# Turning part of the probabilities and of h by VectorE blocks and DRAM in an eight-core graph attention kernel

### What is the reference?

```python
# x (64, 256, 512) f32, adj (256, 256) of 0 and 1, 8 heads of 64
h = relu(layernorm(x))
q, k, v = h @ Wq + bq, h @ Wk + bk, h @ Wv + bv
scores = einsum('bqhd,bkhd->bhqk', q, k) / 8 + (1 - adj) * -1e9
attn = softmax(scores)
x = x + einsum('bhqk,bkhd->bqhd', attn, v) @ Wo + bo
h = relu(layernorm(x))
out = x + einsum('nm,bmd->bnd', adj, h) @ W1 + bias
```

### Which lines change?

The probabilities of steps 12, 16, 20 and 24 (first pair of batches 3 to 6) are no longer turned by TensorE. VectorE turns their 32x32 blocks (`blocks_of`), four transfers write them to DRAM in the order of the result, one transfer reads them back, and ScalarE and VectorE make the high and low parts from SBUF. h of batches 4 to 7 takes the same way in place of the 16 transfers, and is normalised and rectified by ScalarE in place of VectorE. SyncE stores and loads x in the second step of a batch, no longer in the first. `attended_late` is False for every step.

```diff
-        h_blocks = sb("h_blocks", [P, DC, NT, P])
+        h_blocks = sb("h_blocks", [P, QUADS, DC, NT, QUAD])
+        h_aside = nc.dram_tensor("h_aside", (QUADS, QUAD, QUADS, DC * NT * QUAD), F32).ap()
-        prob = sb("prob", [P, 2, NT, N])
+        prob = sb("prob", [P, 2, NT, NT, P])
+        prob_blocks, prob_turned = in_blocks(stage[:, 0, 2:4, :]), in_blocks(stage[:, 1, 2:4, :])
+        prob_aside = nc.dram_tensor("prob_aside", (QUADS, QUAD, QUADS, QUADS * QUADS * QUAD // 2), F32).ap()
+        TURNED_BY_DMA = tuple(range(12, LAST - 4, 4))
 # SyncE
                 for a in range(QUADS):
-                    for q in range(QUADS):
-                        source = h_blocks[a * QUAD:(a + 1) * QUAD, :, :, q * QUAD:(q + 1) * QUAD].rearrange("p k t j -> p (k t) j")
-                        to = h_turned[q * QUAD:(q + 1) * QUAD, :, :].rearrange("p k (t m) -> p (k t) m", t=NT)[:, :, a * QUAD:(a + 1) * QUAD]
-                        sp.dma_start(to, source).then_inc(h_turned_ready, 16)
+                    sp.dma_start(h_aside[:, :, a, :].rearrange("q r x -> r q x"),
+                                 h_blocks[a * QUAD:(a + 1) * QUAD, :, :, :, :].rearrange("p q k t j -> p q (k t j)")).then_inc(h_aside_ready, 16)
+                sp.wait_ge(h_aside_ready, (n - FIRST_BY_BLOCKS + 1) * QUADS * 16)
+                sp.dma_start(h_turned.rearrange("p a k t j -> p (a k t j)"), h_aside.rearrange("q r a x -> (q r) (a x)")).then_inc(h_turned_ready, 16)
+            def turn_probabilities(g):
+                ...
+                sp.wait_ge(prob_blocks_ready, k * 2 + 2)
+                for a in range(QUADS):
+                    sp.dma_start(prob_aside[:, :, a, :].rearrange("q r x -> r q x"),
+                                 prob_blocks[a * QUAD:(a + 1) * QUAD, :, :, :, :].rearrange("p q e c j -> p q (e c j)")).then_inc(prob_aside_ready, 16)
+                sp.wait_ge(prob_aside_ready, (k + 1) * QUADS * 16)
+                sp.dma_start(prob_turned.rearrange("p a e c j -> p (a e c j)"), prob_aside.rearrange("q r a x -> (q r) (a x)")).then_inc(prob_turned_ready, 16)
...
+                if c == 1 and i >= 3:
+                    store_out(i - 3)
+                if by_dma(g):
+                    turn_probabilities(g)
                 if c == 3 and FIRST_BY_BLOCKS <= i + 2 < NB:
                     turn_blocks(i + 2)
-                if c == 0 and i >= 3:
-                    store_out(i - 3)
-                if c == 0 and i >= 3 and i - 3 + RING < NB:
+                if c == 1 and i >= 3 and i - 3 + RING < NB:
                     sp.wait_ge(x_stored[(i - 3) % RING], ((i - 3) // RING) * 16 + 16)
                     load_x(i - 3 + RING)
 # ScalarE, in the step loop: the turned probabilities come ahead of the exponentials
+            def pT_hi_of_turned(g, e):
+                act.wait_ge(prob_turned_ready, turned_count(g))
+                act.wait_ge(attn_filled, g * 2)
+                act.activation(in_quarters(pT[0][:, e, :, :]), prob_turned[:, :, e, :, :].rearrange("p a c j -> p c a j"), ACT.Copy).then_inc(pT_hi_done, 1)
...
-                if g >= 1:
+                if g >= 1 and not by_dma(g - 1):
                     pT_hi(g - 1)
+                if by_dma(g - 1):
+                    for e in range(2):
+                        pT_hi_of_turned(g - 1, e)
...
+                if c == 3 and FIRST_BY_BLOCKS <= i + 2 < NB:
+                    n = i + 2
+                    act.wait_ge(nm1_ready, (n - FIRST_BY_BLOCKS + 2) * NT)
+                    act.wait_ge(drained["ht"], n * 2)
+                    for t in range(NT):
+                        act.activation(h[:, t, :], xr[:, n % RING, t, :], ACT.Relu, bias=nm1[:, t:t + 1],
+                                       scale=rs1[:, t:t + 1]).then_inc(h_ready, 1)
 # VectorE, in the step loop
+            def pT_lo_of_turned(g, e):
+                dve.wait_ge(pT_hi_done, g * 2 + e + 1)
+                dve.tensor_tensor(in_quarters(pT[1][:, e, :, :]), prob_turned[:, :, e, :, :].rearrange("p a c j -> p c a j"),
+                                  in_quarters(f32(pT[0][:, e, :, :])), ALU.subtract).then_inc(pT_ready, 1)
+            def blocks_of(g, e):
+                ...
+                dve.wait_ge(prob_ready, g * 2 + e + 1)
+                dve.transpose(prob_blocks[:, :, e, :, :].rearrange("p q c j -> p c q j"),
+                              prob[:, e, :, :, :].rearrange("p m t (q r) -> p (m t) q r", q=QUADS)).then_inc(prob_blocks_ready, 1)
...
                 logits(g, 0)
-                if g >= 1:
+                if g >= 1 and not by_dma(g - 1) and not by_dma(g):
                     pT_lo(g - 1, 0)
                     pT_lo(g - 1, 1)
                 logits(g, 1)
+                if by_dma(g - 1):
+                    pT_lo_of_turned(g - 1, 0)
+                elif by_dma(g):
+                    pT_lo(g - 1, 0)
                 row_sums(g, 0)
+                if by_dma(g - 1):
+                    pT_lo_of_turned(g - 1, 1)
+                elif by_dma(g):
+                    pT_lo(g - 1, 1)
...
                 row_sums(g, 1)
+                if by_dma(g):
+                    for e in range(2):
+                        blocks_of(g, e)
-                if g >= 1:
+                if g >= 1 and not attended_late(g - 1):
                     omain_of(g - 1)
...
-                    normalise(h, xr[:, n % RING, :, :], mv1, rs1, rs1_ready, h_ready, n)
 # TensorE
             for g in range(1, LAST - 1):
-                turn(g - 1)
+                if not by_dma(g - 1):
+                    turn(g - 1)
                 scores(g)
 # in attend_phase(g, 0)
+                    if by_dma(g):
+                        pe.wait_ge(omain_ready, g * 2)
                     pe.wait_ge(pT_ready, (g + 1) * 2)
```

More of the change, by code:

```diff
@@ L109, in adjacency_layers @@
         QUAD = 32
-        h_blocks = sb("h_blocks", [P, DC, NT, P])
-        h_turned = h[:, :, :].rearrange("p t d -> p (t d)").rearrange("p (k n) -> p k n", n=N)
+        QUADS = P // QUAD
+        h_blocks = sb("h_blocks", [P, QUADS, DC, NT, QUAD])
+        h_turned = h[:, :, :].rearrange("p t d -> p (t d)").rearrange("p (a k t j) -> p a k t j", a=QUADS, k=DC, t=NT)
+        h_aside = nc.dram_tensor("h_aside", (QUADS, QUAD, QUADS, DC * NT * QUAD), F32).ap()
         hT = split_pair("hT", [P, DC, N])
@@ L126, in adjacency_layers, with in_blocks @@
         z = stage[:, 0, 0:NT, :]
+        def in_blocks(tile):
+            return tile.rearrange("p k (s e c j) -> p (k s) e c j", s=2, e=2, j=QUAD)
+        prob_blocks, prob_turned = in_blocks(stage[:, 0, 2:4, :]), in_blocks(stage[:, 1, 2:4, :])
+        prob_aside = nc.dram_tensor("prob_aside", (QUADS, QUAD, QUADS, QUADS * QUADS * QUAD // 2), F32).ap()
         h2 = split_pair("h2", [P, NT, D])
@@ L203, in adjacency_layers @@
         h2_hi_done, h2_ready = sem("h2_hi_done"), sem("h2_ready")
-        h_blocks_ready, h_turned_ready = sem("h_blocks_ready"), sem("h_turned_ready")
+        h_blocks_ready, h_aside_ready, h_turned_ready = (sem(n) for n in ("h_blocks_ready", "h_aside_ready", "h_turned_ready"))
+        prob_blocks_ready = sem("prob_blocks_ready")
+        prob_turned_ready, prob_aside_ready = sem("prob_turned_ready"), sem("prob_aside_ready")
+        TURNED_BY_DMA = tuple(range(12, LAST - 4, 4))
         FIRST_BY_BLOCKS = 4
-        QUADS = P // QUAD
         def f32(ap):
@@ L215, in half_of, with by_dma, attended_late, turned_count @@
             return slice(e * HD, (e + 1) * HD)
+        def by_dma(g):
+            return g in TURNED_BY_DMA
+        def attended_late(g):
+            return False
+        def turned_count(g):
+            return (TURNED_BY_DMA.index(g) + 1) * 16
+        def turned_by_pe(g):
+            return sum(1 for k in range(g + 1) if not by_dma(k))
+        def in_quarters(tile):
+            return tile.rearrange("p m (t a j) -> p (m t) a j", t=NT, j=QUAD)
+        def h_chunks(part):
+            return h_turned[:, :, chunks_of(part), :, :].rearrange("p a k t j -> p (k t) a j")
         block = ctx.enter_context(nc.Block())
@@ L295, in turn_blocks @@
                 for a in range(QUADS):
-                    for q in range(QUADS):
-                        source = h_blocks[a * QUAD:(a + 1) * QUAD, :, :, q * QUAD:(q + 1) * QUAD].rearrange("p k t j -> p (k t) j")
-                        to = h_turned[q * QUAD:(q + 1) * QUAD, :, :].rearrange("p k (t m) -> p (k t) m", t=NT)[:, :, a * QUAD:(a + 1) * QUAD]
-                        sp.dma_start(to, source).then_inc(h_turned_ready, 16)
+                    sp.dma_start(h_aside[:, :, a, :].rearrange("q r x -> r q x"),
[3 more added lines that the diff above has]
+            def turn_probabilities(g):
+                k = TURNED_BY_DMA.index(g)
+                if k > 0:
+                    sp.wait_ge(pT_hi_done, (TURNED_BY_DMA[k - 1] + 1) * 2)
+                    sp.wait_ge(pT_ready, (TURNED_BY_DMA[k - 1] + 1) * 2)
+                else:
+                    for piece in (2, 3):
```

(47 more changed lines are left out.)

### What does the profiler show before the change?

One profiled execution on the slowest core, in us unless ns is written; L12 is line 12 of the kernel. 1 busy time (PEld: TensorE's weight loads), 2 busy tenths in 40 slices (PEclk: granted clock), 3 DMA queues, 4 the chain that ended last, 5 costly groups with the idle time before them and its releaser, 6 DMA issues.

```text
span 338.6 us, 10980 instructions; the slowest of 8 cores (337.6 to 338.6 us)
## 1 busy us (share of the span) xinstructions
PE 331.7 (98%) x4511; PEld 313.0 (92%) x4511; DVE 247.3 (73%) x700; ACT 222.2 (66%) x583; POOL 180.4 (53%) x213
## 2 busy tenths in 40 slices
PE   8899999999999999999999999999999999999996
PEld 7889999999999999999999999999999999999885
DVE  3787878688779864988469886698658763768663
ACT  2788877677877476674766658674766756775340
POOL 2174856665387726373294724765254642874341
PEclk9999999999999999999999999999999999999999
DMA  6978600000002023200240012400230001000103
GB/s 154 270 187 215 176 2 2 2 3 4 2 2 33 2 41 86 66 3 10 39 128 16 2 22 41 131 2 3 38 91 2 3 22 44 1 2 2 64 0 126
DMA packets 28362, 17.23 MB, mean 51 GB/s; under 512 B 18060, under 2 KB 22680, under 8 KB 28312
## 3 DMA queue, kind: packets, MB, share of 16 engines
q1 hardware_dynamic: 28152, 16.00, 18.4%
q0 software_dynamic: 160, 0.52, 0.9%
HBM read 10.23 MB, written 4.19 MB: 43 GB/s over the span
## 4 chain that ended last, share of the span: by engine, by line
PE 86%; DVE 4%; SPq 3%; DMA 2%; ACT 2%; issue 1%; POOL 1%; POOLq 0%; ACTq 0%; DVEq 0%
PE dense L912 37%; PE dense L856 24%; PE probT L1017 9%; PE score L998 7%; PE probT L980 4%; DMA xr<-L_gnn_Wv 2%; PE dense L1136 2%; SPq L259 1%; PE score L1136 1%; PE dense L1153 1%; DVE hT_lo L599 1%; SPq L269 1%; DVE pT_lo L599 1%; ACT prob L553 1%; PE score L835 0%
## 5 line engine op out<-in xcount | busy, mean ns | idle before, releaser
L402 POOL TENSOR_TENSOR prob<-prob,rtotal 128x512 f32<-128x512 f32 x64 | 65.8, 1042 | 71.1 <-DVE rtotal L672 71.0
L553 ACT ACTIVATE prob<-logit,low 128x256 f32<-128x256 f32 x128 | 64.3, 504 | 31.1 <-DVE low L725 30.4
L856 PE MATMUL dense<-hT_hi,wq_hi 64*128 64x256 f32 x208 | 58.3, 280 | 0.1
L856 PE MATMUL dense<-hT_hi,wk_hi 64*128 64x256 f32 x208 | 58.2, 280 | 0.0
L856 PE MATMUL dense<-hT_hi,wk_lo 64*128 64x256 f32 x208 | 57.8, 278 | 0.0
L856 PE MATMUL dense<-hT_hi,wq_lo 64*128 64x256 f32 x208 | 57.7, 278 | 0.0
L856 PE MATMUL dense<-hT_lo,wk_hi 64*128 64x256 f32 x208 | 57.6, 277 | 0.0
L856 PE MATMUL dense<-hT_lo,wq_hi 64*128 64x256 f32 x208 | 57.6, 277 | 0.0
L690 DVE SCALAR_TENSOR_TENSOR omain<-probT,bias_cols,orest 64x256 f32<-64x256 f32 x64 | 30.6, 478 | 32.1 <-ACT orest L495 30.9
L725 DVE CUSTOM_DVE_ANT_0 logit<-score,mask 128x256 f32<-128x256 f32 x128 | 48.4, 415 | 6.4 <-PE score L998 6.4
L361 POOL TENSOR_TENSOR oT_lo<-omain,oT_hi 128x256 fp32r<-128x256 f32 x32 | 23.7, 741 | 49.9 <-ACT oT_hi L499 49.9
(11 more groups left out here) (199 smaller groups left out, 1108.6 us busy)
## 6 DMA issues: line engine op xcount, KB each, us to landing
xr<-x SPq DMA_DIRECT2D x7, 512.0 KB, 4.3
out<-xr SPq DMA_DIRECT2D x7, 512.0 KB, 3.0
h<-h_blocks SPq DMA_DIRECT2D x64, 32.0 KB, 2.0
stage<-L_gnn_Wq SPq DMA_DIRECT2D x4, 256.0 KB, 6.3
stage<-L_gnn_Wk SPq DMA_DIRECT2D x4, 256.0 KB, 6.6
xr<-L_gnn_Wv SPq DMA_DIRECT2D x2, 512.0 KB, 7.8
stage<-L_gnn_Wo SPq DMA_DIRECT2D x4, 256.0 KB, 5.0
stage<-L_gnn_weight SPq DMA_DIRECT2D x4, 256.0 KB, 7.0
```

Source lines behind the costliest of these rows:

```text
L402: pool.tensor_tensor(prob[:, e, :, :], prob[:, e, :, :], rtotal[:, e * NT:(e + 1) * NT].unsqueeze(2).to_broadcast((P, NT, N)), ALU.mult).t ...
L553: act.activation(prob[:, e, t, :], logit[:, e, t, :], ACT.Exp, bias=low[:, k:k + 1], scale=-1.0, accum_out=total[:, k:k + 1]).then_inc(exp ...
L856: mm = pe.matmul(accs[part][:, 0:N], (wq, wk)[part][s][own, k, cols(c)], hT_of(n // PAIRS)[m][own, k, :], start=(phase == 0 and k == 0 and ...
```

### How fast was the old version?

| | |
|---|---|
| time, median of 3 runs | 339.87 us (339.87 to 343.17) |
| the profiled execution: its own time | no time of its own is recorded beside the three above (339.87, 339.87, 343.17) |
| the profiled execution: span, slowest core | 338.6 us (cores 337.6 to 338.6) |
| TensorE matmul busy | 331.7 us, 98% |
| VectorE, ScalarE, GpSimd busy | 247.3, 222.2, 180.4 us |
| chain that ended last | TensorE 86%, VectorE 4%, SyncE's queue 3%, DMA 2%, ScalarE 2% |
| granted TensorE clock | 1.000 on seven cores, 0.999 on one |

### What did the forecast say?

The prediction took TensorE to bound the kernel: 10 to 15 us of waits at four attend phases, less 2.7 us for removed transposes, a net of +8 to +12 us, gave 351 us, range 344 to 358.

### Faster or slower?

Run time went up by 5.0%.

The changed kernel takes 357.31 us (median of 4 runs, 356.38 to 358.8) against 341.41 us for the kernel before on the same chip (4 runs, 339.87 to 343.17); the ratio is 1.0499, with a 95% interval of 1.0466 to 1.0532. The profiled execution took 356.86 us and its span is 355.1 us, 16.5 more than the 338.6 of before.

A forecast was written before the change was run, and what follows sets the result against it.

The forecast's parts named there:

- TensorE bounds the kernel: Whole kernel: TensorE is at 9 tenths in nearly every slice at clock 1.000.
- The removed transposes: Four changed steps: each loses one block of TensorE transposes, at most 0.68 us, giving back at most 2.7 us.
- Two legs, the parts and the order: GpSimd's probabilities to attend: 10.8 us plus about 1 against 8.2 available, so TensorE waits 2.6 to 3.7 us per step.
- The price of a wait is its length: Four attend phases: 10 to 15 us of wait counted as time, with nothing added for a slower clock.
- the forecast net of 8 to 12: Whole kernel: 10 to 15 us of waits less 2.7 for the removed transposes, a net of +8 to +12 us.
- The late exponentials: Rest of each such step after the attend phase: long enough to catch up the late exponentials, no size given.
- Nothing to count for h: Leaving out 16 transfers and moving h's normalising to ScalarE touches only engines with idle time: counted as nothing.
- The way to a time that is not slower: Both transfers take about 2 us, order costs nothing, 8.2 us holds: 338 us; faster by over 1% 0.04, within 1% 0.08.

### Why was the prediction right on the wait and wrong on the size?

The main cause, measured on the profiled core: TensorE waits about 11.6 us for the probabilities that went through DRAM, and because it stands idle in those waits its clock falls to a half at three of the four, which costs another 4.9 us. The transposes that are gone give back 1.9 us. With only h's part of the change the kernel took 340.15 us (ratio 1.000); with 18 spare matmuls in each wait, which keep the clock, 352.12 us against the changed kernel's 357.31.

**TensorE bounds the kernel, so a wait at the attend phase goes straight into the time.** Right. The waits and the slow stretches, less what the missing transposes give back, are 14.5 of the 16.5 us by which the span of the profiled core grew; nearly all of the rest is another idle time of this one core, far ahead of the first turned step.

**The removed transposes give back at most 2.7 us.** Right as a bound; 0.47 us each, 1.9 in all. The 0.68 us of a group's row counts the end of its last matmul, which overlaps the next group; the distance to the next group's start is the price.

**Two legs, the parts and the order do not fit into the slack: 2.6 to 3.7 us of wait in each step, 10 to 15 in all.** The wait came out near the forecast, 2.5 to 3.4 us and 11.55 in all on the profiled core (9.9 to 13.6 over the eight), but partly by luck, since both sides of the sum were off. The way took 12.8 us in step 17, not 11.8: from the first of the four writes to the read's issue 4.4 us, not 3.0. The slack, from the finished probabilities to the moment at which TensorE could have attended, was 9.9 us (168.31 to 178.21), not 8.2. The probabilities are ready 5.30 us behind the first score matmul (163.01 to 168.31) and no longer 6.82 (157.49 to 164.31), for two reasons that the forecast left out. With h's part of the change alone it is 5.91 us, because VectorE no longer normalises h ahead of the logits and starts them 0.9 us earlier. And in the step whose probabilities go by DMA, the change puts the low parts of the step before behind all logits, the second one behind the first row sum too: 0.6 us. I read the removed turn out of the diff and missed both. The errors of 1.0 and 1.7 us partly cancel. That the two legs are the larger part of the wait is measured: without them, and with v times wrongly placed probabilities, 1.06 us of wait was left in each step and the kernel took 344.09 us. That rest is VectorE's second low part, which took 1.70 us beside GpSimd: with GpSimd's subtractions moved away as well it went, but came back in the next step, and the time stayed at 343.89 us.

**The price of a wait is its length.** This is the step that failed: the forecast took TensorE's time as wait only, at a clock of 1.000 as in the profile before, and put the clock at nothing. On the profiled core idle times of 2.33, 2.79 and 3.14 us stand with some 3 us at 0.50 each, about 1.6 us lost each time; one of 2.25 us does not. The waits less what the transposes give back are 9.7 us, inside the forecast net of 8 to 12; the 4.85 us of slow clock make 14.5 of them. With 18 spare matmuls in each wait the clock stayed at 1.000 and the kernel took 352.12 us. The line between 2.25 and 2.33 us is this core's alone: on the others one idle time of 1.93 us was followed by a slow stretch and one of 3.27 us was not. All eight cores had a mean clock of 0.981 to 0.986. The Trainium skill, page "TensorE: Matmul & The Clock Gate", section "What's actually happening", describes a gate that sets the array's clock by how busy TensorE has been of late, with a half rate as the resting state; the run with spare matmuls agrees, with a clock of 1.000 on every core.

**The late exponentials are caught up within the step.** Right. In the changed kernel no wait of TensorE follows from them. But putting them ahead of the turned parts did not bring the microsecond that the order seems to cost: GpSimd then multiplied beside VectorE's low parts, and these took 2.76 us instead of 1.36. That kernel took 360.49 us. Its transfers also took longer in two of the four steps, which is not explained.

**Nothing to count for h.** Right for h's part alone, 340.15 us and ratio 1.000. Together with the turned probabilities it adds, by the traces, the 0.9 us above to each step's slack.

**The way to a time that is not slower was transfers of about 2 us each and an order that costs nothing, at 338 us.** It was further off than that: with no transfer of the probabilities at all the kernel took 344.09 us. The two legs, writes and read, took 4.3 to 5.3 us and 4.0 to 4.6 us in the changed kernel, with a store of 512 KB issued 0.4 us behind the read. Putting the store ahead of the writes shortened the read to 3.2 us (median) and lengthened the writes by about as much or more: 360.26 us.

What stays open: why the transfers of the same kernel differ so much from step to step, what besides its length decides whether an idle time of 2 to 3 us brings the slow clock, and whether an attend phase put off by a whole step would hold; none of it was tried.

### What carries over to other kernels?

When TensorE is the bound and runs at full clock, a new wait costs its length and possibly a slow stretch behind it; look in the windows after the wait, and on every core. Waits of 2.5 to 3.4 us cost 1.4 times their length on the profiled core, (11.55 + 4.85) / 11.55. Taking work off the bounding engine pays only if the replacement's whole chain, from the last writer to the first reader, fits into the distance that the order of the program leaves; here 0.47 us of saved work was bought with a chain of 12.8 us. Read that distance from the changed order, since a reordering or work moved off an engine in the same diff can move it by more than the saved work (here 1.5 us). And remember that work moved off one place of a shared path (GpSimd beside VectorE, a store beside a transfer) tends to come back at the next.

### What did the runs show of the hardware?

- VectorE's tensor_tensor with both inputs in SBUF and GpSimd's tensor_tensor hinder each other: two 128x512 subtractions of VectorE take 1.29 to 1.36 us when GpSimd is idle as each begins and 2.76 or 3.00 us beside GpSimd, and GpSimd's pair of additions 3.41 us instead of 2.52. The Trainium skill, page "SBUF — State Buffer", section "SBUF: two separate sides", calls the port pair that the two share an exclusive lock: the one that starts first, a VectorE operation with two SBUF inputs or a GpSimd operation that reads SBUF, has it for its whole instruction. The runs agree in who is slowed, and over several instructions both sides are longer. In step 17 of the changed kernel VectorE's second low part began at 180.44 and kept its 0.67 us, while GpSimd's pair of multiplications, begun at 180.61, took 2.41 us instead of 2.04. The low parts made from PSUM in the kernel before took no longer beside GpSimd, and GpSimd's pair took its usual 2.5 us:

```profile
170.41 1.28 DVE L599 SCALAR_TENSOR_TENSOR pT_lo<-probT,pT_hi 128x512 fp32r<-128x512 f32 x2
170.05 2.56 POOL L377 TENSOR_TENSOR h_lo<-stage,h_hi 128x512 fp32r<-128x512 f32 x2
```

- On the eight cores of the changed kernel TensorE stood idle 32 times for 1.55 to 3.69 us ahead of these attend phases, and 22 times its clock went from 2.4 to 1.2 GHz for some 3 us (twice for nearly 7). The length alone does not tell which: idle times of 1.93 and 2.04 us were followed by the slow clock, those of 2.41, 2.50 and 3.27 us were not. The clock fell between 1.3 us before TensorE went on and 1.5 us after, so much of the loss can lie behind the gap.
- On the same queue a 512 KB store lengthened the transfer that it lay beside: 3.2 us for the read with no store behind it, 4.1 us with it (medians), and for the median write 3.7 us with the store ahead of it, against 2.9.
